# Node layer 2 on transposed fp32r operands for the second tile of each pair too, and the first pair's preparation moved into group 2's edge step

**Trace summary.** How to read it: one execution, slowest core, us unless ns; L and a number is a source line. 1 busy time by engine, 2 the same in 40 slices (tenths; PEclk the granted TensorE clock), 3 DMA queues, 4 the chain that set the end, 5 groups by cost and what they waited for, 6 DMA issues and landing times.

```text
span 933.0 us, 20316 instructions
## 1 busy us (share of the span) xinstructions
PE 900.9 (97%) x5960; PEld 779.8 (84%) x5960; DVE 797.0 (85%) x2255; ACT 648.4 (70%) x1278; POOL 526.0 (56%) x551
## 2 busy tenths in 40 slices
PE   4879999999999999999999999999999999999987
PEld 4668888888888888888888888888888888888876
DVE  6878899899889889989988998998998898899763
ACT  1457777767777777776777777777677677777754
POOL 7756646655655664665665566466566556645110
PEclk9979999999999999999999999999999999999999
DMA  7244665565666566566556556655655655655442
GB/s 216 73 141 125 192 191 178 177 207 171 177 206 189 168 194 193 174 180 203 173 177 211 181 169 190 201 172 176 205 175 178 209 179 169 202 194 167 143 141 92
DMA packets 121302, 164.67 MB, mean 176 GB/s; under 512 B 18912, under 2 KB 71008, under 8 KB 121184
## 3 DMA queue, kind: packets, MB, share of 16 engines
q1 hardware_dynamic: 108640, 137.58, 46.9%
q0 software_dynamic: 12544, 25.72, 10.2%
HBM read 117.76 MB, written 45.46 MB: 175 GB/s over the span
## 4 chain that ended last, share of the span: by engine, by line
PE 91%; DVE 5%; ACT 1%; SPq 1%; issue 1%; DMA 0%; DVEq 0%; ACTq 0%
PE l_ps L548 33%; PE l_ps L563 18%; PE l_ps L553 16%; PE agg_ps L513 7%; PE edge_ps L496 5%; PE node_ps L504 4%; PE l_ps L572 2%; PE l_ps L573 2%; PE l_ps L576 2%; DVE h L842 1%; PE node_ps L488 1%; DVE st L801 1%; SPq L313 0%; DVE lo L849 0%; DVE st L806 0%
## 5 line engine op out<-in xcount | busy, mean ns | idle before, releaser
L410 POOL DMA_INDIRECT gath<-in_x,src_all x196 | 204.4, 1043 | 52.6 <-issue 46.5
L410 POOL DMA_INDIRECT gath<-in_x,dst_all x196 | 192.1, 980 | 59.7 <-issue 59.7
L433 POOL TENSOR_TENSOR ea_lo<-ea_in,ea_hi 128x512 fp32r<-128x512 f32 x45 | 58.3, 1296 | 223.6 <-DVE lo L860 223.6
L704 ACT ACTIVATE h<-xin,shift,rs 128x128 f32<-128x128 f32 x392 | 165.2, 485 | 0.0
L548 PE MATMUL l_ps<-hi,w1n_hi 128*128 128x512 f32 x392 | 155.2, 396 | 0.8 <-ACT hid L690 0.8
L548 PE MATMUL l_ps<-hi,w1n_lo 128*128 128x512 f32 x392 | 154.9, 395 | 0.0
L553 PE MATMUL l_ps<-lo,w1n_hi 128*128 128x512 f32 x392 | 123.2, 395 | 0.0
L842 DVE TENSOR_SCALAR h<-gath,rs,shift 128x128 f32<-128x128 f32 x392 | 105.7, 347 | 2.0 <-DVE shift L833 0.3
L873 DVE TENSOR_TENSOR hid_lo<-hid,hid_hi 128x512 fp32r<-128x512 f32 x98 | 68.2, 701 | 39.3 <-ACT hid_hi L696 38.4
L563 PE MATMUL l_ps<-w2e,hid 128*128 128x128 f32 x784 | 95.9, 275 | 2.3 <-ACT hid L685 2.3
L563 PE MATMUL l_ps<-w2n,hid 128*128 128x128 f32 x784 | 98.1, 278 | 0.0
(11 more groups left out here) (110 smaller groups left out, 1971.0 us busy)
## 6 DMA issues: line engine op xcount, KB each, us to landing
win<-rel_rows SPq DMA_DIRECT2D x392, 98.0 KB
xin<-in_x_tiles SPq DMA_DIRECT2D x98, 256.0 KB, 5.4
out<-res SPq DMA_DIRECT2D x98, 256.0 KB, 3.3
rel_rows<-rel_row SPq DMA_DIRECT2D x49, 392.0 KB, 2.4
ea_in<-in_ea_t SPq DMA_DIRECT2D x49, 256.0 KB, 3.6
xt<-in_x_turned SPq DMA_DIRECT2D x49, 256.0 KB, 4.7
gath<-in_x,src_all POOLq DMA_INDIRECT x196, 4.6
gath<-in_x,dst_all POOLq DMA_INDIRECT x196, 4.6
```

The source lines that it names most:

```text
L410: nc.gpsimd.indirect_dma_start(gath[b][:, s, k, :], None, x, bass.IndirectOffsetOnAxis(ap=idx[:, e * T + k:e * T + k + 1], axis=0)).then_i ...
L704: last = nc.scalar.activation(h[r][:, k, :], xin[r][j % 3][:, k, :], ACT.Identity, bias=shift[j % 2][:, b:b + 1], scale=rs[j % 2][:, b:b + 1])
```

**Old kernel.**

- median of 3 runs: 935.4 us (934.75 to 936.45)
- profiled execution, its own time: 934.8 us
- span of its trace: 933.0 us
- TensorE busy: 900.9 us (97%)
- VectorE busy: 797.0 us (85%)
- ScalarE busy: 648.4 us (70%)
- GpSimd busy: 526.0 us (56%)
- busy in the stretch 484 to 868 us (384 us): TensorE, VectorE, ScalarE, GpSimd: 384.00, 340.25, 283.10, 226.49 us
- granted clock, 60 to 80 us, and from 80 us on: 0.77, 1.00

**Reference program.**

```python
h = relu(layernorm(x))                                         # over the 128 features
rel = mlp(concat([h[src], h[dst], edge_attr]), re_w1, re_b1, re_w2, re_b2)   # relu between
agg = segment_sum(rel, dst, num_segments=50000)
out = x + mlp(concat([h, agg]), ea_w1, ea_b1, ea_w2, ea_b2)
```

**Change tried.**

- Layer 2 of tile r = 2 becomes `layer2_turned` too: 16 matmuls of plain fp32 become 6 in fp32r. ScalarE gets a high copy of its hidden values (`high_hidden`) and VectorE a subtraction for the low part (`low_hidden`), two of each per pair.
- The output and the residual input of tile r = 2 are transposed (`xt`), so GpSimd's `keep_x` (x plus bias) goes, and the result of r = 2 is made by `scalar_tensor_tensor` as that of r = 1.
- ScalarE's and VectorE's orders in the joint step take up the new operations; the square root (`deviations`) moves behind the second hidden activation.
- SyncE reads window starts for tile 1 of a later pair ahead of its two last stores.
- Head: VectorE makes the first normalisation ahead of `decide`; TensorE no longer waits for it and makes 8 instead of 14 filling products; pair 0's transposes and window sums, with their high and low parts, move from `enter` into group 2's edge step; pair 0's normalisation is made one group earlier.

```diff
@@ sync
             def joint_step(e, j):
                 for r in (1, 2):
                     if j + 1 < NJ:
-                        load_window(r, j + 1)
+                        load_window(r, j + 1, ahead.get((r, j + 1)))
...
-                load_xt(j + 1, True)
+                for r in (1, 2):
+                    load_xt(r, j + 1, True)
                 for r in (1, 2):
                     if j + 3 < NJ:
                         load_x(r, j + 3)
+                if j + 2 < NJ:
+                    ahead[1, j + 2] = begins_of(1, j + 2)
                 store_rel(e, True)
                 store(1, j, True)
@@ gpsimd
                 if e + 1 < EG:
                     low_ea(e + 1)
-                keep_x(2, j, True)
                 set_dst(e)
@@ tensor
-            pe.wait_ge(ctrl_set, 1)
-            keep_busy(14)
+            keep_busy(8)
             turn_edges(0)
...
             def edge_step(e, last, fast):
                 turn = edge_turn(e, fast)
                 layer1(0, e, turn, 0)
                 layer1(0, e, turn, 1)
-                layer2(0, turn)
-                if e < FIRST:
+                if last:
+                    turn_nodes(1, 0)
+                layer2(turn)
+                if last and fast:
+                    sum_window(1, 0)
+                if last:
+                    turn_nodes(2, 0)
+                elif e < FIRST:
                     keep_busy(6)
                 if e + 1 < EG:
                     turn_edges(e + 1)
+                if last and fast:
+                    sum_window(2, 0)

             def enter(fast):
                 pe.wait_ge(split[1], 1)
                 pe.wait_ge(w2_split, 1)
-                pe.wait_ge(loaded[1], LOADS)
-                for r in (1, 2):
-                    turn_nodes(r, 0)
-                    (sum_window if fast else sum_windows)(r, 0)
+                pe.wait_ge(loaded[1], LOADS[1])
...
@@ tensor, joint_step
-                layer2(0, turn)
-                layer2_turned(j, turn + 1)
+                layer2(turn)
+                layer2_turned(1, j, turn + 1)
                 if j + 1 < NJ:
                     turn_nodes(2, j + 1)
                     sum_window(2, j + 1)
-                layer2(2, turn + 2)
+                layer2_turned(2, j, turn + 2)
@@ scalar, joint_step
-                hidden(0, turn, 0, before_edge(e, True))
+                hidden(turn, 0, before_edge(e, True))
                 if more:
                     normalise(2, j + 1, True, range(0, 2))
+                hidden(turn, 1, before_edge(e, True))
                 deviations(e + 1, some(e + 1, EG), pair_of(e + 1))
-                hidden(0, turn, 1, before_edge(e, True))
                 if more:
                     normalise(2, j + 1, True, range(2, T))
-                hidden_turned(j, turn + 1, 0)
-                hidden_turned(j, turn + 1, 1)
-                high_hidden(j, turn + 1, 0, before_node(1, j, True))
-                hidden(2, turn + 2, 0, before_node(2, j, True))
-                high_hidden(j, turn + 1, 1, before_node(1, j, True))
-                hidden(2, turn + 2, 1, before_node(2, j, True))
+                hidden_turned(1, j, turn + 1, 0)
+                hidden_turned(1, j, turn + 1, 1)
+                high_hidden(1, j, turn + 1, 0, before_node(1, j, True))
+                hidden_turned(2, j, turn + 2, 0)
+                high_hidden(1, j, turn + 1, 1, before_node(1, j, True))
+                high_hidden(2, j, turn + 2, 0, before_node(2, j, True))
+                hidden_turned(2, j, turn + 2, 1)
                 if more:
                     high_nodes(1, j + 1, True)
+                high_hidden(2, j, turn + 2, 1, before_node(2, j, True))
                 if e + 1 < EG:
                     high_edges(e + 1)
                 edge_highs(e, True)
@@ vector
+            dve.wait_ge(idx_loaded, 32)
+            nc.vector.tensor_copy(dst_f[:, :], dst_all[:, :]).then_inc(dst_cast, 1)
             compare_rows()
-            find_starts()
             split_weights(0)
             low_ea(0)
-            decide()
+            find_starts()
             prepare(0, 0, None)
             normalise_edges(0, range(T))
+            decide()
             low_edges(0)
@@ vector, joint_step
                 if more:
                     mark(1, j + 1)
-                low_hidden(j)
+                low_hidden(1, j)
+                low_hidden(2, j, range(0, 1))
                 if more:
                     low_nodes(1, j + 1)
+                low_hidden(2, j, range(1, C))
                 if e + 1 < EG:
                     low_edges(e + 1)
                 edge_results(e, True)
@@ vector, pair_step
                     node_results(2, j - 1, fast)
-                low_hidden(j)
+                low_hidden(1, j)
...
                 node_results(1, j, fast)
+                low_hidden(2, j)
```

**Predicted.** TensorE was taken to bound the 46 joint steps. From 935.4 us, plus 16 for the joint steps, minus 8 for the head, plus 1 for the last pair, came 944.4; forecast 944 us, between 927 and 955 us.

**Outcome.** The kernel now needs 0.61% more time.

| | before | after |
|---|---|---|
| median | 936.0 us | 941.4 us |
| ratio to before, 95% interval | | 1.0061 (1.0051 to 1.0072) |
| profiled execution, its own time | 934.8 us | 944.4 us |
| span of its trace | 933.0 us | 942.2 us |

The changed kernel is slower by 0.6%. Both medians are of 11 executions; the 935.4 us of the time before is the median of three of them. One execution of before took 1296.24 us, in a slow state, and only fast executions are in the ratio. The other ten of before lie between 934.75 and 938.71 us, those of the changed kernel between 939.65 and 944.54 us. The profiled one is among the longest of these, so its trace shows a difference of 9.2 us where the medians show 5.4.

The account below looks back on a forecast made before the run.

Parts of the forecast that it names:

- The saving of the new layer 2: Joint step, layer 2 of tile 2 on TensorE: the change removes about 0.35 us of TensorE's work per step.
- The wait in the joint step: Mark of tile 2 ends about 513.6, wanted at 513.00; TensorE waits about 0.7 us per step, net 16 us over 46.
- The rival: Joint step: VectorE's idle 1.5 us absorbs both subtractions; step 17.65 us, kernel about 916; faster by over 0.2%: chance 0.25.
- The end: Last pair: its hidden values pass two more operations before layer 2, costing about 1 us.
- The head: Start of kernel: stall of 3.31 us before pair 0's transposes, waits around it, low clock, shorter filling give back 8 us.

**Why the prediction came out right, and which of its terms did not.**

**The outcome.** The kernel went from 936.0 to 941.4 us, slower by 0.6%; 944 us was forecast, and slower as the likeliest way. The main cause is the order of operations on ScalarE and VectorE in the last three steps, the pair steps: there the traces show 50.4 us against 42.0, while the 46 joint steps grew by 2.9 us and the start shrank by 2.2. With tile 2's high copies and subtractions moved, in these steps alone, behind the high parts of the next tile 1 and behind the mark of tile 2, they took 41.0 us and the kernel 933.5 us, faster than before. The same kind of cause kept the joint steps from paying: there the saving of 0.37 us a step was eaten by a wait of 0.44 us that the order made, and with one subtraction and one copy moved behind the mark the kernel took 926.2 us. Each of the two orders, put right alone, turns the loss into a gain; both together were not run.

**The saving of the new layer 2, right.** About 0.35 us of TensorE's work per joint step was forecast. The six products take 1.48 us where the sixteen instructions took 1.76, and the product behind them follows 0.09 us sooner: 0.37 us.

**The wait in the joint step, right in kind, forecast too large.** The forecast was that the mark of tile 2 comes late, because one more subtraction stands ahead of it on VectorE and one more copy on ScalarE, and that TensorE then waits 0.7 us. It waits 0.44 us. Two parts were mis-sized. ScalarE's copy delayed the low part of tile 1 by 0.21 us (from 508.81 to 509.10, less 0.08 by which this step's products lie later in the second trace), not by 0.35. From that low part to the mark it is 3.61 us, where it was 3.24: the subtraction added 0.37 us, since VectorE's short waits between the operations took up the rest, and not the 0.5 that was reckoned. So a step grew by 0.05 us instead of 0.35, and 46 steps by about 2 to 3 us instead of 16. That the wait is one of order was shown: with that subtraction and that copy placed behind the mark and behind the edges' high parts, a step fell to 17.60 us and the kernel took 926.2 us.

**The rival, that VectorE's idle time takes up the subtractions.** It was given as the way to a step of 17.65 us, with 1.5 us of idle time a step; the busy time from 484 to 868 us leaves 2.0 us (43.75 us in 21.4 steps). In the changed kernel it did not come about, but its premise is true: in the kernel with that subtraction and copy moved VectorE was busy 95% of the time, TensorE had no idle time, and a step took 17.60 us. The Trainium skill, in "Perfetto Trace Analysis", section "Identifying the Most-Contended Engine", takes the engine with the highest occupancy as the one to optimise first. By it VectorE, busy 94% of that stretch in the changed kernel, comes ahead of ScalarE (78%) and GpSimd (53%). VectorE did not need less work, though: its share rose to 95% when the order was put right, and the time fell by 15.2 us.

**The end, the step that failed.** The forecast looked at the last pair alone, at its hidden values' longer way, and gave it 1 us. The last step grew by 1.2 us, of which 0.6 are that longer way (at full clock it takes 14.26 us against 13.64) and 0.6 the lower clock at its start. The forecast did not go through the two pair steps before, in which the same two additions stand ahead of everything that TensorE waits for: both high copies ahead of the copy that frees `node_ps`, both subtractions ahead of the mark. These steps took 17.9 and 17.6 us, where they took 15.2 and 13.1. A part of this is the clock: TensorE waited 0.97 and 2.48 us within about 4 us, and its granted clock was 0.54 in the five microseconds behind. Over the two pair steps and the start of the last, the products at the lower clock took 5.05 us longer than at full speed. The other 3.4 of the 8.4 us are waits. With filling products in those waits the clock stayed at 1.00, though the filling itself put the window sums off by 2.0 us; the last three steps took 47.4 us and the kernel 939.9 us. The order alone, put right, brought both the waits and the clock back. The Trainium skill, in "PSUM — Partial Sum Buffer", section "Engine vs sequencer instructions", states that the queues of ScalarE and VectorE are strictly first in, first out. The trace agrees: the copy of `node_ps` began at 901.27 us, behind two copies from 900.23 on whose subtractions VectorE made only at 903.75, though its own input was there (the transposes began at 898.98 and took 0.60 us).

**The head, right in direction, too large.** A gain of 8 us was forecast from the wait of 3.31 us before pair 0's transposes, the waits around it, the low clock behind it and the shorter filling. With the old head put back the changed kernel took 945.8 us, 4.4 us more. The wait turned into two others, of 2.83 and 2.05 us, for VectorE's marks; the clock in the 20 us from 60 us on was 0.83 where it was 0.77, and between 0.77 and 0.91 in other kernels with the new head; and the shorter filling gained nothing, since the first edge transposes waited 0.95 us for VectorE's normalisation and began at 21.77 us, and the first layer-1 product came at 23.51 us, where it had been at 23.29.

**So the sum came out right by luck, by parts that offset each other**: by the traces the joint steps were forecast 13 us too long (16 against 2.9, the first one's lower clock included) and the end 7 us too short (1 against 8.4), and the first joint step began 2.2 us earlier where 8 were forecast for the head. The direction was luck too. The reason given for a slower kernel was the joint step, and it held for 2.9 us only; without the loss at the end, which was not foreseen, the kernel with its joint steps as they are took 933.5 us, 0.3% less than before.

**What to carry to other kernels.**

When an operation is added to an engine's fixed list, go through every stage in which that list runs, the short ones at the end too, and ask at each place what stands behind it and who waits for that. An addition that nearly breaks even in one stage can cost several microseconds in another where fewer other operations hide it. Put additions whose result is used late behind those whose result another engine waits for, even where the engine is 95% busy.

**What the runs showed of the hardware that I had not expected.**

- TensorE's clock fell in the pair step with waits of 0.97 and 2.48 us close together (0.54 in the stretch behind), and not in that of before, with one wait of 2.19 us in the same place (1.00 throughout). The window sum took 1.44 instead of 0.83 us, and over two such places the slower products came to 5.05 us, more than the 3.4 us by which the waits had grown.
- When it falls differs between kernels with the same waits. In the one with the joint step's order changed, the first pair step had waits of 0.98 and 2.47 us, the window sum behind them still took 0.83 us, and the products went to the lower clock 1.4 us after its start; that step took 17.0 us instead of 17.9:
```profile
887.24 0.63 PE L508 MATMUL node_ps<-ident,h 128*128 128x128 f32 x4 [0.98 <-ACT hi L677]
890.34 0.83 PE L517 MATMUL agg_ps<-hot,win 128*128 128x128 bf16 x12 [2.47 <-DVE hot L930]
...
891.30 0.39 PE L576 MATMUL l_ps<-hid_hi,w2n_lo 128*128 128x512 f32 x1
...
891.78 0.63 PE L576 MATMUL l_ps<-hid_hi,w2n_lo 128*128 128x512 f32 x1
```
- 22 filling products per step kept the clock at 1.00 in those waits, but 16 of them, 32 instructions in the trace, took 3.57 us (902.92 to 906.49), 0.22 us a product, and outlasted the wait by 1.1 us.
- The changed kernel's times spread over 4.9 us (11 executions), those of the kernel with the end put in order over 3.4 us (10 executions). The two shortest of the changed kernel had a mean granted clock of 0.992 and 0.991, the two longest 0.982 and 0.984. That the clock's falls make that spread was not tested.
